# A metaformer block (convolved attention and routed experts): another order of work before the attention loop, and the channel scales of q and k multiplied on VectorE instead of GpSimd

### Which function is being tuned?

```python
h = layer_norm_channels(x)                                 # 384 channels, eps 1e-6
q, k, v = split(h @ w_qkv.T + b_qkv)                       # 12 heads of 32
q = layer_norm(dwconv3x3(q, w_pool_q), g_q, b_q)           # over the head's 32 channels; k and v likewise
attn = (q * 32 ** -0.5) @ k.T + rel_h + rel_w              # 1024 x 1024 for each head, rel_* = q by tables
o = softmax(attn) @ v + q
x = x + o @ w_proj.T + b_proj
t = layer_norm_tokens(x)
p, route = top1(softmax(t @ Ws + bs))                      # 9 experts, expert 0 is common to all
e(i) = gelu(t @ W1[i] + b1[i]) @ W2[i] + b2[i]
out = x + where(route == 0, e(0) * p / p, p * e(route) + (1 - p) * e(0))
```

### What does the change do?

The order ahead of the loop of group 0 is written out by hand on each engine. Normalised input, q weights and q projection come first, and the input is normalised in two halves. The first convolution is done in two parts of rows. Only the row maxima of two heads are made before the scores begin; those of the other two, six of the eight taps that VectorE adds for v (`V_CUT` to the end) and v's centring and normalising are done around the first steps of the loop. DMA turns k and q head by head. In group 1 the front is shifted by three steps. The multiplication by the channel scales of q and k moves from GpSimd (`gains`) into VectorE's `normalise`. The addition of the projection's bias to x, on GpSimd, is cut into eight parts, each behind a later step. The edits of ScalarE, of JOBS and of helper functions follow the same order and are left out below.

```diff
-QKV_AT, CENTER_AT = (0, 2, 14), (5, 12, 22)
-EARLY_AT = (23, 25)
-QT_AT, REL_AT, REL_HI_AT, K_HI_AT = 8, (8, 9), (13, 14), 16
+QKV_AT, CENTER_AT = (0, 2, 16), (5, 12, 24)
+EARLY_AT = (23, 27)
+QT_AT, REL_AT, REL_HI_AT, K_HI_AT = 9, (9, 10), (14, 15), 16
 LATE_TO, EARLY_FROM = 16, 20
 PROJ_AT, TOKENS_AT = 21, 31
-CONV_CUT, V_AT = 4, 17
+CONV_CUT, V_CUT, V_AT = 4, 3, 17
 ROOT_STEPS = 3
-GAIN_AT, ROOT_AT = (5, 12), (24, 26)
+FIRST_ROWS = H // 2 - 1
+HEADS_FIRST = 2
+SHIFT = 3
+ROOT_AT = (26, 27)
 WEIGHTS_AT = (13, 14, 16, 22, 25, 26)
 OUT_LAST_AT = 3
+BIAS_AT = 3
...
+def shift_of(g):
+
+    return SHIFT if g == 1 else 0
+
+
+def early_from(g):
+
+    return EARLY_FROM + (2 if g == 1 else 0)
...
+def first_maxima(r):
+
+    return [("max", r, th, 0) for th in range(NT)]
+
+
 def max_half(g, n, i):
 
     jobs = max_jobs(n, g, 1) + max_jobs(n, g + 1, 0)
+    if g == 0 and n < GH - HEADS_FIRST:
+        jobs = first_maxima(HEADS_FIRST + n)
...
@@ -528,16 +564,22 @@
                 if f >= 2:
 
                     sp.wait_ge(scores_full, 2 * STEPS * (f - 1))
+                if f == 0:
+                    sp.wait_ge(k_hi_written, g)
+                    sp.wait_ge(one_hot_rows, 1)
+                    turn("k1", stack_k1[p], 0)
                 sp.wait_ge(q_lo_written, g)
+                if f == 1:
+                    turn_q2(0, 1, GH - 1)
                 sp.wait_ge(rel_hi_written, 2 * g)
-                for r in range(GH):
+                for r in range(GH if f else 1):
                     turn("q1", stack_q1[p], r)
                 if f:
-                    turn_q2(f - 1, 1, GH - 1)
-                sp.wait_ge(k_hi_written, g)
-                sp.wait_ge(one_hot_rows, 1)
-                for r in range(GH):
-                    turn("k1", stack_k1[p], r)
+                    if f > 1:
+                        turn_q2(f - 1, 1, GH - 1)
+                    sp.wait_ge(k_hi_written, g)
+                    for r in range(GH):
+                        turn("k1", stack_k1[p], r)
 
...
@@ -554,7 +596,9 @@
                 if f == 0:
                     for r in range(GH):
                         turn_k2(f, r)
-                    for r in range(GH):
+                        if r + 1 < GH:
+                            turn("k1", stack_k1[p], r + 1)
+                            turn("q1", stack_q1[p], r + 1)
                         turn_q2(f, 0, r)
...
-            def gains(g, ty):
-
-                yv = cent[ty][:, :, :, :]
-                for h in range(2):
-                    b, n = at(("center", ty, h, g))
-                    pool.wait_ge(aux_done[b], n + 1)
-                pool.tensor_tensor(yv, yv, gain[:, ty, :, :].unsqueeze(1).to_broadcast([P, NT, GH, HD]), ALU.mult).then_inc(gain_done, 1)
...
-            def bias():
-
-                pool.wait_ge(x_reloaded, 16)
-                pool.tensor_tensor(x[:, :, :], x[:, :, :], bp_row[:, :].unsqueeze(1).to_broadcast([P, NT, D]),
-                                   ALU.add).then_inc(bias_added, 1)
+            def bias(t):
+
+                if t == 0:
+                    pool.wait_ge(x_reloaded, 16)
+                pool.wait_ge(probs_ready, 2 * (STEPS * (NG - 1) + BIAS_AT + t))
+                pool.tensor_tensor(x[:, t, :], x[:, t, :], bp_row[:, :], ALU.add).then_inc(bias_added, 1)
...
+            pe.wait_ge(consts, 1)
+            turn_input(0)
+            turn_weights(0, (0,))
+            pe.wait_ge(rel_loaded, N_REL)
+            pe.wait_ge(consts, 3)
+            tables(0)
+            project_heads(0, 0, 0)
+            turn_input(1)
+            project_heads(0, 1, 0)
+            turn_weights(0, (1,))
+            for h in range(2):
+                project_heads(1, h, 0)
+            pe.wait_ge(consts, 4)
+            for h in range(2):
+                centered(0, h, 0)
+            tables(1)
+            turn_weights(0, (2,))
+            pe.wait_ge(b1_loaded, 16)
+            bank, full = begin(("b1", 0, 0, 0))
+            nc.tensor.transpose(bank[:, 0:E * NF], b1_raw[:, :], ident[0:E * NF, 0:E * NF]).then_inc(full, 1)
+            for h in range(2):
+                project_heads(2, h, 0)
+            turn_queries(0)
+            for h in range(2):
+                relative(0, h)
+            for h in range(2):
+                centered(1, h, 0)
+            for r in range(HEADS_FIRST):
+                row_maxima(first_maxima(r))
+            turn_weights(1)
...
+                    if (g, n) == (0, 1):
+                        for h in range(2):
+                            centered(2, h, 0)
+                    if (g, n) == (0, 2):
+                        for h in range(2):
+                            project_heads(0, h, 1)
...
+                if first_half:
+                    for job in (("table", 0, 0, 0), ("qkv", 0, h, 0)):
+                        b, c = at(job)
+                        act.wait_ge(aux_done[b], c + 1)
+                    rows = slice(0, FIRST_ROWS) if h == 0 else slice(FIRST_ROWS, H)
+                    nc.scalar.activation(conv[0].rearrange("p (y w) -> p y w", w=W)[:, rows, :], image[0][:, rows, 0:W], ACT.Copy,
+                                         scale=taps[:, 0, 0:1]).then_inc(first_taps if h else first_rows, 1)
+                    return
...
+            step(input_stats(range(HT)))
+            input_var(0)
+            input_stats(range(HT, HT + 2))
+            normalise_input(0)
+            step(input_stats(range(HT + 2, NT)))
+            input_var(1)
+            normalise_input(1)
...
-                    dve.wait_ge(gain_done, 2 * g + (ty + 1))
+                    yv = cent[ty][:, :, :, :]
+                    if g == 0 and ty == 0:
+                        dve.wait_ge(affine_scaled, 1)
+                    if g == 0 and ty == 1:
+                        dve.wait_ge(consts, 7)
                     step(nc.vector.tensor_tensor(src, src, by, ALU.mult))
-                    yv = cent[ty][:, :, :, :]
-                    maxima(g - 1, CENTER_AT[ty] + (3 if ty else 2))
+                    step(nc.vector.tensor_tensor(yv, yv, gain[:, ty, :, :].unsqueeze(1).to_broadcast([P, NT, GH, HD]), ALU.mult))
+                    maxima(g - 1, shift_of(g) + CENTER_AT[ty] + (3 if ty else 2))
                     nc.vector.tensor_tensor(yv, yv, shift[:, ty, :, :].unsqueeze(1).to_broadcast([P, NT, GH, HD]),
                                             ALU.add).then_inc(affine_done, 1)
...
+                if g == 1:
+                    for n in range(HEADS_FIRST, GH):
+                        maxima(0, n - HEADS_FIRST + 1)
+                        if n == HEADS_FIRST:
+                            statistics(2, 0)
+                    normalise(2, 0)
...
+            convolve(0, 0, rows=(0, FIRST_ROWS))
+            convolve(0, 0, rows=(FIRST_ROWS, H))
+            convolve(1, 0, 1, CONV_CUT)
+            statistics(0, 0)
+            normalise(0, 0)
+            convolve(1, 0, CONV_CUT)
+            dve.wait_ge(q_hi_written, 1)
+            low(dve, ts_q1[:, :, :, 0:HD], cent[0][:, :, :, :], ts_q1[:, :, :, 3 * HD:P]).then_inc(q_lo_written, 1)
+            convolve(2, 0, 1, V_CUT)
+            statistics(1, 0)
+            normalise(1, 0)
+            dve.wait_ge(rel_landed, 16 * 2 * RPT)
+            nc.vector.tensor_copy(ts_q1[:, :, :, 2 * HD:3 * HD].rearrange("p r t c -> p t r c"),
+                                  rel[:, :, P:2 * P].rearrange("p t (j r) -> p t r j", r=GH)).then_inc(rel_hi_written, 1)
+            dve.wait_ge(k_hi_written, 1)
+            low(dve, ts_k[1][:, :, :, 0:HD], cent[1][:, :, :, :], ts_k[0][:, :, :, 0:HD]).then_inc(lo_written, 1)
+            dve.wait_ge(rel_hi_written, 2)
+            for c in range(2):
+                rel_low(dve, c, 0)
+            for r in range(HEADS_FIRST):
+                row_maxima(first_maxima(r))
+            convolve(2, 0, V_CUT)
```

More of the change, by code:

```diff
@@ L82, in front_jobs @@
     halves = range(2)
+    n -= shift_of(g)
     jobs = []
-    jobs += [("qkv", ty, h) for ty, h in halves_at(QKV_AT, n) if ty or g == 0]
+    jobs += [("qkv", ty, h) for ty, h in halves_at(QKV_AT, n) if ty]
     jobs += [("center", ty, h) for ty, h in halves_at(CENTER_AT, n)]
@@ L113, in tail_jobs @@
     return jobs
[L116 to L119, removed]
+JOBS = [("xT", k, 0, 0) for k in range(KD)] + [("w", 0, 0, 0), ("table", 0, 0, 0), ("qkv", 0, 0, 0)]
+JOBS += [("xT", k, 1, 0) for k in range(KD)] + [("qkv", 0, 1, 0), ("w", 1, 0, 0)] + [("qkv", 1, h, 0) for h in range(2)]
+JOBS += [("center", 0, h, 0) for h in range(2)] + [("table", 1, 0, 0), ("w", 2, 0, 0), ("b1", 0, 0, 0)]
+JOBS += [("qkv", 2, h, 0) for h in range(2)] + [("qT", 0, h, 0) for h in range(2)] + [("rel", t, 0, 0) for t in range(NT)]
+JOBS += [("center", 1, h, 0) for h in range(2)] + [j for r in range(HEADS_FIRST) for j in first_maxima(r)]
+JOBS += [("w", ty, 0, 1) for ty in range(3)]
 for g_ in range(NG):
     for n_ in range(STEPS):
+        if (g_, n_) == (0, 1):
+            JOBS += [("center", 2, h, 0) for h in range(2)]
```

(177 more changed lines are left out.)

140 lines of the change are left out of this document (70 added, 70 removed).

### Where does the old version spend its time?

How to read it: one execution, slowest core, us unless ns; L and a number is a source line. 1 busy time by engine, 2 the same in 40 slices (tenths; PEclk the granted TensorE clock), 3 DMA queues, 4 the chain that set the end, 5 groups by cost and what they waited for, 6 DMA issues and landing times. The chain is left out here.

```text
span 807.4 us, 11384 instructions
## 1 busy us (share of the span) xinstructions
PE 698.4 (87%) x4144; PEld 393.5 (49%) x4144; DVE 552.5 (68%) x796; ACT 360.8 (45%) x647; POOL 91.3 (11%) x106
## 2 busy tenths in 40 slices
PE   4653388797999798879989898999999999999985
PEld 3252223442433342313223455645788888878862
DVE  4595889889879989987755176446166657566564
ACT  3337115566445467325545224023166555564640
POOL 2511020110020110051001000220000000000004
PEclk9967589899899799889999799999999999999998
DMA  4004810147021047127240020194089999999835
GB/s 122 16 30 122 167 20 13 47 99 141 7 53 27 27 119 171 55 34 243 60 154 1 1 88 1 62 370 136 16 333 347 364 354 372 364 346 373 301 127 166
DMA packets 109682, 118.06 MB, mean 146 GB/s; under 512 B 59389, under 2 KB 101897, under 8 KB 109513
## 3 DMA queue, kind: packets, MB, share of 16 engines
q1 hardware_dynamic: 107625, 111.43, 43.8%
q0 software_dynamic: 2016, 6.10, 2.2%
HBM read 91.06 MB, written 13.86 MB: 130 GB/s over the span
## 5 line engine op out<-in xcount | busy, mean ns | idle before, releaser
L1332 ACT ACTIVATE prob_T<-S 128x512 f32<-128x512 f32 x192 | 104.8, 596 | 132.3 <-PE S L917 132.1
L1452 DVE TENSOR_REDUCE row_max<-AUX 128x1 f32<-128x512 f32 x192 | 124.9, 685 | 32.9 <-PE AUX L898 31.2
L898 PE MATMUL AUX<-stack_k,stack_q 128*128 128x512 f16 x192 | 75.2, 412 | 48.4 <-DVE row_max L1452 28.6
L917 PE MATMUL S<-stack_q,stack_k 128*128 128x512 f16 x384 | 103.2, 393 | 0.0
L1471 DVE SCALAR_TENSOR_TENSOR conv<-image,taps,conv 128x1024 f32<-128x1024 f32 x72 | 92.3, 1283 | 14.1 <-ACT conv L1221 12.5
L1577 DVE SCALAR_TENSOR_TENSOR w_lo<-stage,w_hi 128x1536 f16<-128x1536 f32 x48 | 81.9, 1754 | 19.2 <-ACT w_hi L1304 19.2
L1656 DVE TENSOR_SCALAR hh<-gelu 128x512 f16<-128x512 f32 x69 | 29.4, 425 | 84.0 <-ACT gelu L1388 72.7
L898 PEld LDWEIGHTS AUX<-stack_k,stack_q 128*128 128x128 f16 x192 | 19.0, 99 | 134.3 <-issue 60.7
L1024 PE MATMUL DEN<-w_hi,hh 128*128 128x384 f16 x204 | 66.5, 326 | 5.5 <-DVE w_lo L1577 2.4
L1304 ACT ACTIVATE w_hi<-stage 128x1536 f16<-128x1536 f32 x48 | 68.5, 1504 | 3.4 <-DMA stage<-in_L_ffn_W 3.3
L1024 PE MATMUL DEN<-w_lo,hh 128*128 128x384 f16 x204 | 66.5, 326 | 0.0
(11 more groups left out here) (233 smaller groups left out, 990.6 us busy)
## 6 DMA issues: line engine op xcount, KB each, us to landing
w<-in_L_ffn_W SPq DMA_DIRECT2D x48, 768.0 KB, 5.9
stage<-in_L_ffn_W SPq DMA_DIRECT2D x48, 768.0 KB, 7.0
rel_rows<-rel_or_w SPq DMA_DIRECT2D x12, 392.0 KB, 2.5
rel_or_w<-rel_rows SPq DMA_DIRECT2D x24, 128.0 KB, 3.2
slot_in<-bp_row SPq DMA_DIRECT2D x15, 192.0 KB, 2.5
normed_or_o<-slot_in SPq DMA_DIRECT2D x15, 192.0 KB, 7.3
slot_out<-normed_or_o POOLq DMA_DIRECT2D x14, 192.0 KB, 5.8
rel_or_w<-in_L_conv_w_qkv SPq DMA_DIRECT2D x3, 576.0 KB, 5.2
```

The lines of the kernel that those rows point to most:

```text
L898: nc.tensor.matmul(bank[:, :], stack_q1[p][:, r, t * P:(t + 1) * P], stack_k1[p][:, r, h * HALF:(h + 1) * HALF], start=True, stop=True).th ...
L917: mm = nc.tensor.matmul(S[:, u % SB, :], k[:, r, t * P:(t + 1) * P], q[:, r, h * HALF:(h + 1) * HALF], start=(k is not stack_k2), stop=(k ...
L1332: nc.scalar.activation(prob_T[:, N % PROBS, j, :], S[:, u % SB, :], ACT.Exp).then_inc(probs_ready, 1)
L1452: nc.vector.tensor_reduce(row_max[:, r, t, h:h + 1], AUX[b][:, :], AX.X, ALU.max).then_inc(aux_done[b], 1)
```

### How long did it take before?

| what | value |
|---|---|
| time, median of 3 | 808.38 us |
| the profiled execution: its time, its span | 809.01 us, 807.4 us |
| TensorE matmul busy | 698.4 us (87%) |
| VectorE busy | 552.5 us (68%) |
| ScalarE busy | 360.8 us (45%) |
| GpSimd busy | 91.3 us (11%) |
| mean granted TensorE clock | 0.933 of full speed |

### What was predicted before the run?

The prediction saw a latency chain with nothing saturated ahead of group 0's loop, and VectorE 89% busy inside it. Front 13, scales 2 and bias 4 us sum to 19 us: 789 us forecast, range 775 to 802 us.

### Faster or slower?

The edit saved 1.1% of the run time.

The changed kernel takes 799.90 us (median of 4 runs, 799.84 to 800.17), the kernel before 808.89 us on the same chip (807.28 to 810.47). The ratio is 0.989, 95% interval 0.9869 to 0.991: 9 us faster. The forecast was 789 us, a gain of 19 us with a range of 775 to 802 us. The direction held and the time lies in the range, but the size was wrong by a factor of two.

What follows compares the result with a forecast made beforehand.

Steps and rivals of the forecast that it cites:

- The term of the bias: GpSimd's bias beside v's multiplication (7.65 us instead of 1.22): cut up and placed later, it should give back about 4 us.
- the 13 us of the front: Ahead of group 0's loop: scores 36 us earlier, less 23 us of work moved into the loop, leaves about 13 us.
- The starts: Front of group 0: row maxima start near 73 us instead of 86, scores near 84 us, 36 us earlier.
- The balance: Group 0's loop, VectorE already 89% filled: deferred maxima (11 us), taps (8) and v's statistics and normalising (4) cost 23 us.
- nothing changes: Loops 1 and 2 and the experts behind them should stay as they are.
- deferred work is paid for in the first loop: Group 0's loop: most of the 36 us is given back, because 23 us of VectorE's work is only moved there.
- The scales: Scales on VectorE: six times 1.22 us added against six times 1.59 us of slowed head_var removed, 2 us gained.
- The way in which it might have ended slower: Group 0's v ready too late, scores stall, VectorE's loop stretches, group 1's front carries it on: 812 us; slower 0.06.

### Why was the prediction right in direction and wrong in size?

The forecast was a sum of three gains: 13 us from the new order in front of the loops, 4 us from cutting up GpSimd's bias, 2 us from moving the scales to VectorE, 19 us in all. The changed kernel is 9 us faster (808.89 to 799.90 us). That the direction came true is owed to the bias, the smaller term, and not to the front that was to bring most.

**The main cause is the bias.** The kernel before with GpSimd's bias addition cut into eight parts, and nothing else changed, takes 797.66 us against 808.44: 10.8 us faster. The changed kernel with the addition in one piece again takes 806.32 us, ratio 0.9971 where the changed kernel has 0.989: nearly all of the gain is gone. In one piece it takes GpSimd 6.7 us, and VectorE's multiplication of v, started 0.07 us after it, takes 7.7 us instead of 1.2 and ends 1.08 us after it. The Trainium skill, page SBUF — State Buffer, section "SBUF: two separate sides", states that VectorE and GpSimd have a pair of ports in common under an exclusive lock: when a VectorE instruction has two inputs in SBUF and a GpSimd instruction reads SBUF, the one that starts first keeps the pair for its whole length and the other is blocked. The trace agrees: GpSimd started first, and VectorE took 7.67 us for 1.22 us of work. The edit cuts the addition up and moves it to later steps at once, and which of the two is needed was not tested.

**The term of the bias was mis-sized: 4 us forecast, 6.5 us (undone) to 10.8 us (alone) measured.** The lengths of 7.65 and 1.22 us in the profile before give 6.4 us for the hold; I took 4 of them, and no measurement stood behind the discount. In the profiles the hold costs more than its length. VectorE empties TensorE's banks, so TensorE stands 5.6 us in the kernel before (7.6 us with the piece put back). Afterwards the granted clock in the kernel before is 0.50 of full speed (the 1.2 GHz level) from 355 to 360 us and 0.69 over the 10 us from 355; four matmuls of the scores take 1.91 us there and 1.03 us at full clock. Steps 60 to 64 of the loops take 18.4 us with the piece and 10.3 without it, 8.1 us less. The rest of the 10.8 us I can place only in part: another 1.8 us appear at steps 84 to 86, in a stretch where the granted clock is 0.88 before and 1.00 with the parts. But the changed kernel with the fronts of groups 1 and 2 put back to their old steps, which has no long piece either, is at 0.88 there too, and the changed kernel with the piece put back takes 8.5 us for these two steps like the fast ones. So that stretch is no sure effect of the bias.

**The step that failed is the 13 us of the front.** It was 36 us of earlier scores less 23 us of work moved into the loop. The new order and the scales together gave 2.1 us with the bias in one piece (808.44 to 806.32), and with the bias in parts they cost 2.2 us (797.66 with the parts alone, 799.90 with all; ratios 0.9865 and 0.989, whose intervals overlap). So what was to be the largest gain is nothing, within about 2 us. The parts of that step:

- The starts were nearly right: row maxima forecast at 73 us and measured at 73.5, scores forecast at 84 and measured at 87.8, TensorE having waited 4.0 us for the second head to be turned.
- The balance came out smaller. At its first step the changed kernel was 33 us ahead, and at step 32, the start of the next group, 7.0 us: 26 us were given back instead of 23. VectorE did the same work up to there (187.2 us before, 186.5 changed) and was idle for 54.0 us before and 47.7 changed. At 120.1 us it had done 90.8 us of work against 83.5, which is already 7 us ahead and not 13. The balance counted VectorE as busy with the deferred work from the first score on, but until 120 us it waited 5.6 us for group 1's first tap, 2.0 us for squares and 0.7 us for a root. The 5.6 us are not the fault of the six deferred taps: with five of them left out VectorE still waits 5.2 us there.
- These 7 us were given back in group 1's loop, where the forecast said that nothing changes. The lead at step 60 was 0.4 us (3.4 us in the execution with the bias in one piece, a kernel that is the same up to there). The later step numbers for the fronts of groups 1 and 2 did much of it: VectorE waits 2.7 us for v's first tap of group 2, and more behind it. With the old step numbers put back, all together, the kernel takes 795.25 us, 4.7 us less. I had read the new numbers in the diff and given them no price.
- That deferred work is paid for in the first loop was right. With 6.4 us of taps left out of it, the kernel takes 791.63 us, by the ratios 8.2 us less than the changed kernel. This does not show that VectorE's amount of work alone sets that loop, since the taps also stand in TensorE's way.

**What stays open.** With the old step numbers the new front and the scales are worth 2.4 us (797.66 to 795.25). In its profile that kernel is 15.6 us ahead of the kernel with only the bias in parts at step 24, 3.9 us at step 32 and 2.9 at step 60. Group 1's shift by three steps isn't the reason: without it the time is 796.71 us, which can't be told from 795.25, and the lead is 2.3 us at step 24 and at step 32. Why the moved work costs nearly all of the lead by step 32, and not only the 23 us of the sum, was not isolated.

**The scales: 2 us forecast, none measured.** VectorE's own multiplication with the kernel before otherwise as it was takes 807.50 us against 808.44, ratio 0.9996 (0.9979 to 1.0013). The forecast counted six of nine head_vars held by GpSimd's multiplication; it was five, each 1.77 to 1.79 us instead of 0.18, and the sixth hold fell on another operation, which took 2.47 us instead of 0.55. So 9.9 us went and 7.3 us came, and VectorE's busy time fell by 2.6 us. It did not arrive as time: the interval ends at 1.7 us faster.

**The way in which it might have ended slower** (scores standing still for v, then a stretched loop, 812 us) did not come. v of group 0 was ready at 111.5 us, before the products with it were due at 118.3 us. But its last part, a front that carries on the damage to later groups, is close to what the later step numbers did.

### What carries over to other kernels?

Price each piece of a change at a mark that all versions share, such as the start of a loop's step: an early start is worth only what the limiting engine has done more by then. Take more than one execution for such marks, since here they scattered by up to 3.6 us. Look through the trace for an operation of unusual length against its siblings (7.65 us beside 1.22): one long GpSimd instruction beside VectorE was worth more here than a rewritten prologue, and cutting it up and placing it behind later steps is a small edit. When new step numbers come with such a rewrite, check for each later stage whether the limiting engine now arrives before its input.

### What did the hardware show that I had not expected?

- A hold of VectorE by 6.4 us cost 8.1 us in the four steps around it. TensorE stood 5.6 us, and the granted clock was 0.50 of full speed, the 1.2 GHz level, in the 5 us from 355 and 0.69 over 10 us.
- A VectorE operation of 128x32 elements, 0.18 us by itself, took 1.79 us when it began beside a GpSimd multiplication of 2.36 us: at 144.23 us in the kernel before it starts 0.61 us after GpSimd's and ends at 146.02, 0.04 us after it. Row maxima, whose input is in PSUM, were not held: the one that starts at 375.47 us in the kernel with only the bias in parts lies within a GpSimd piece (375.10 to 376.09) for 0.62 us and took its usual 0.68 us.
- The same instructions in front of the loops, up to the same first score, ended at 84.8, 85.6 and 88.4 us in three executions of kernels that do not differ there (read as the start of the first exponential). So a lead of under 4 us in one pair of profiles says little without the medians.
